# y statistics by bn_stats on VectorE, two rows loaded repeated, new engine orders with spare products, stores by halves

## The edit

- y's mean and variance come from two `bn_stats` and a `bn_aggr` on DVE, in place of sums gathered by the residual product and a square pass on ACT; POOL negates the mean and adds epsilon. The normalisation stays add, then multiply.
- The rows `inv_inter` and `s_down` are loaded to all 128 partitions by two transfers of their own, in place of a load to four partitions and a spread by DVE. POOL clears a shorter tile.
- The exponent's bias is a `tensor_scalar`, on POOL for tiles 0 and 1.
- All five orders are new: products of gate and up stand mostly on POOL, some transposed rows are kept by DVE, the check of weights of DVE goes to ACT and all checks stand further ahead; flag sum and judgement stand ahead of the last output steps; eight pairs of spare products are put into PE's order.
- Every tile is stored in two halves, tile 3's half 1 ahead of its half 0.

```diff
--- before.py
+++ after.py
@@ -20,6 +20,9 @@
 SCALE_MIN = 1e-8
 LIMIT = 10.0
 WARM_UP = 12
+SPARE = 2
+SPARE_IN_GATE = 8
+SPARE_IN_SCORE = 8
 LAID_OUT = 4
 QUADRANT = 32
 
@@ -32,49 +35,49 @@
 
 
 LOADS = """
-x0_half:0 x0_half:1 x:1 ctx_t:0 smooth_rows:0 other_rows:0 x:2 ctx:0 ctx_t:1 ctx_t:2 x:3 ctx:1 ctx:2 w_gate:0
-ctx_t:3 w_gate:1 ctx:3 w_up:0 w_up:1 w_down:0 w_down:1
+x0_half:0 x0_half:1 x:1 ctx_t:0 other_rows:0 smooth_rows:0 x:2 ctx:0 ctx_t:1 x:3 ctx:1 ctx_t:2 w_gate:0 ctx:2
+ctx_t:3 w_gate:1 ctx:3 w_up:0 w_up:1 s_down:0 w_down:0 w_down:1 inv_inter:0
 """
-LAST_HALVES = (0, 1)
-ADDED_BY_DMA = ()
+STORES = "half0:0 half1:0 half0:1 half1:1 half0:2 half1:2 half1:3 half0:3"
 DVE_ORDER = """
-x_stats0:0 x_stats1:0 x_mean:0 x_stats1:1 x_stats0:1 x_mean:1 spread_inv_gate:0 row_max:0 exp_bias:0 x_stats1:2
-spread_inv_up:0 exp_inv:0 x_stats0:2 x_mean:2 y_made0:0 y_made1:0 y_mean:0 spread_s_down:0 row_max:1 exp_bias:1
-y_var:0 spread_s_gate:0 x_stats0:3 x_t_kept0:2 exp_inv:1 x_stats1:3 x_mean:3 y_made0:1 most_up:0 row_max:2
-exp_bias:2 scale_up:0 inverse_up:0 y_made1:1 y_mean:1 most_gate:0 spread_inv_inter:0 exp_inv:2 inverse_gate:0
-y_made0:2 y_made1:2 y_mean:2 spread_s_up:0 row_max:3 exp_bias:3 y_var:2 smoothed_up:1 most_gate:1 scale_gate:1
-inverse_gate:1 exp_inv:3 most_up:1 y_made1:3 scale_up:1 y_made0:3 y_mean:3 inverse_up:1 most_gate:2 gate_made:0
-scale_gate:2 inverse_gate:2 most_up:2 up_made:0 inverse_up:2 inter_made:0 inter_clipped:0 gate_made:1
-most_gate:3 scale_gate:3 inverse_gate:3 most_inter:0 up_made:1 most_up:3 inverse_inter:0 gate_made:2
-inverse_up:3 rounded_up:3 up_made:2 inter_made:2 inter_clipped:2 most_inter:1 scale_inter:1 inverse_inter:1
-gate_made:3 most_inter:2 scale_inter:2 inverse_inter:2 up_made:3 inter_made:3 inter_clipped:3 down_scaled0:0
-down_scaled1:0 most_inter:3 down_scaled0:1 inverse_inter:3 down_scaled1:1 down_scaled0:2 res_added1:1
-down_scaled1:2 down_scaled0:3 res_added1:2 down_scaled1:3 res_added1:3 checked:3 checks_summed:0 judged:0
+x_stats1:0 x_stats0:0 x_mean:0 x_stats1:1 x_stats0:1 x_mean:1 spread_inv_up:0 spread_s_up:0 row_max:0 x_stats1:2
+x_t_kept0:1 x_stats0:2 spread_inv_gate:0 exp_inv:0 x_mean:2 y_made1:0 spread_s_gate:0 row_max:1 y_stats1:0
+y_made0:0 y_stats0:0 y_aggr:0 x_stats0:3 exp_inv:1 x_stats1:3 x_mean:3 y_made1:1 y_stats1:1 y_made0:1 row_max:2
+exp_bias:2 y_stats0:1 y_aggr:1 most_up:0 most_gate:0 scale_up:0 scale_gate:0 exp_inv:2 inverse_up:0
+inverse_gate:0 y_made1:2 y_made0:2 y_stats1:2 row_max:3 exp_bias:3 y_stats0:2 y_aggr:2 most_gate:1 scale_gate:1
+inverse_gate:1 exp_inv:3 most_up:1 scale_up:1 y_made1:3 y_made0:3 inverse_up:1 y_stats0:3 y_stats1:3 most_up:2
+y_aggr:3 gate_made:0 inverse_up:2 most_gate:2 scale_gate:2 inverse_gate:2 q_kept_up:1 up_made:0 smoothed_gate:3
+gate_made:1 most_gate:3 scale_gate:3 inverse_gate:3 up_made:1 most_up:3 scale_up:3 inverse_up:3 gate_made:2
+most_inter:0 inter_made:1 inter_clipped:1 up_made:2 scale_inter:0 inverse_inter:0 q_kept_up:3 most_inter:1
+scale_inter:1 inter_clipped:2 gate_made:3 q_kept_inter:0 inverse_inter:1 up_made:3 most_inter:2 down_scaled0:0
+inter_clipped:3 inverse_inter:2 checks_summed:0 down_scaled1:0 most_inter:3 down_scaled0:1 inverse_inter:3
+down_scaled1:1 res_added1:1 judged:0 down_scaled0:2 down_scaled1:2 down_scaled0:3 down_scaled1:3 res_added1:3
+res_added0:3
 """
 ACT_ORDER = """
-x_centred:0 x_t_kept0:0 x_t_kept1:0 x_centred:1 exp_made:0 probs_t_kept:0 x_t_kept0:1 x_t_kept1:1 x_centred:2
-y_squared:0 exp_made:1 probs_t_kept:1 x_t_kept1:2 x_centred:3 exp_made:2 x_t_kept0:3 probs_t_kept:2 y_squared:1
-x_t_kept1:3 rounded_gate:0 y_squared:2 exp_made:3 probs_t_kept:3 q_kept_gate:0 q_kept_up:0 rounded_gate:1
-silu_loaded:0 y_squared:3 q_kept_gate:1 silu_made:0 rounded_gate:2 q_kept_up:1 rounded_up:2 q_kept_gate:2
-silu_made:1 rounded_gate:3 q_kept_up:2 q_kept_gate:3 silu_made:2 q_kept_inter:0 q_kept_up:3 checked:0
-silu_made:3 rounded_inter:2 q_kept_inter:1 checked:1 q_kept_inter:2 rounded_inter:3 q_kept_inter:3 checked:2
-checked:4 checked:5
+x_centred:0 x_t_kept1:0 x_t_kept0:0 x_centred:1 exp_made:0 probs_t_kept:0 x_t_kept1:1 x_centred:2 exp_made:1
+probs_t_kept:1 x_t_kept1:2 x_t_kept0:2 x_centred:3 exp_made:2 x_t_kept1:3 probs_t_kept:2 x_t_kept0:3 checked:0
+rounded_gate:0 rounded_up:0 exp_made:3 probs_t_kept:3 q_kept_up:0 q_kept_gate:0 rounded_gate:1 silu_loaded:0
+rounded_up:1 q_kept_gate:1 checked:1 rounded_up:2 silu_made:0 checked:2 q_kept_gate:2 q_kept_up:2 rounded_gate:3
+silu_made:1 q_kept_gate:3 silu_made:2 checked:3 rounded_inter:0 checked:4 silu_made:3 checked:5 q_kept_inter:1
+rounded_inter:2 q_kept_inter:2 rounded_inter:3 q_kept_inter:3
 """
 POOL_ORDER = """
-x_rstd:0 x_rstd:1 x_rstd:2 y_rstd:0 y_normed:0 smoothed_up:0 smoothed_gate:0 x_rstd:3 rounded_up:0 scale_gate:0
-y_var:1 y_rstd:1 y_normed:1 smoothed_gate:1 y_rstd:2 y_normed:2 smoothed_gate:2 smoothed_up:2 rounded_up:1
-y_var:3 y_rstd:3 y_normed:3 scale_up:2 smoothed_gate:3 smoothed_inter:0 smoothed_up:3 scale_inter:0 inter_made:1
-scale_up:3 rounded_inter:0 inter_clipped:1 smoothed_inter:1 smoothed_inter:2 rounded_inter:1 smoothed_inter:3
-res_added0:0 scale_inter:3 res_added1:0 res_added0:1 res_added0:2 res_added0:3
+x_rstd:0 exp_bias:0 x_rstd:1 exp_bias:1 x_rstd:2 y_rstd:0 y_normed:0 smoothed_up:0 smoothed_gate:0 y_rstd:1
+y_normed:1 x_rstd:3 smoothed_gate:1 smoothed_up:1 y_rstd:2 y_normed:2 smoothed_up:2 smoothed_gate:2 scale_up:2
+y_rstd:3 y_normed:3 rounded_gate:2 inter_made:0 smoothed_up:3 inter_clipped:0 smoothed_inter:0 rounded_up:3
+smoothed_inter:1 inter_made:2 smoothed_inter:2 rounded_inter:1 inter_made:3 scale_inter:2 smoothed_inter:3
+res_added0:0 scale_inter:3 res_added1:0 res_added0:1 res_added0:2 res_added1:2
 """
 PE_ORDER = """
-x_turned0:0 x_turned1:0 scored:0 x_turned1:1 x_turned0:1 probs_turned:0 attended0:0 attended1:0 scored:1
-x_turned0:2 x_turned1:2 probs_turned:1 attended0:1 scored:2 attended1:1 x_turned0:3 probs_turned:2 x_turned1:3
-attended0:2 attended1:2 scored:3 q_turned_up:0 q_turned_gate:0 probs_turned:3 attended0:3 attended1:3
-projected_gate:0 q_turned_gate:1 projected_up:0 q_turned_up:1 projected_gate:1 q_turned_gate:2 projected_up:1
-q_turned_up:2 projected_gate:2 q_turned_gate:3 projected_up:2 q_turned_inter:0 q_turned_up:3 projected_gate:3
-projected_up:3 lowered0:0 q_turned_inter:1 lowered1:0 q_turned_inter:2 lowered0:1 lowered1:1 lowered0:2
-q_turned_inter:3 lowered1:2 lowered0:3 lowered1:3 flag_summed:0
+warm:0 warm:1 x_turned1:0 x_turned0:0 warm:2 warm:3 warm:4 scored:0 warm:5 x_turned0:1 x_turned1:1
+probs_turned:0 warm:6 attended1:0 scored:1 attended0:0 x_turned0:2 probs_turned:1 x_turned1:2 attended1:1
+attended0:1 scored:2 x_turned1:3 x_turned0:3 probs_turned:2 warm:7 attended0:2 attended1:2 scored:3
+q_turned_gate:0 q_turned_up:0 probs_turned:3 attended1:3 attended0:3 projected_gate:0 q_turned_gate:1
+projected_up:0 q_turned_up:1 projected_gate:1 q_turned_up:2 q_turned_gate:2 projected_up:1 projected_gate:2
+q_turned_gate:3 projected_up:2 q_turned_up:3 projected_gate:3 q_turned_inter:0 projected_up:3 lowered0:0
+q_turned_inter:1 lowered1:0 lowered0:1 q_turned_inter:2 lowered1:1 flag_summed:0 lowered0:2 q_turned_inter:3
+lowered1:2 lowered0:3 lowered1:3
 """
 
 
...
@@ -212,6 +215,7 @@
                 where[s][t] = e
         signals = {s: {e: sem(f"{s}_{e}") for e in sorted(set(at.values()))}
                    for s, at in where.items() if s not in WITHOUT_STAGE_SIGNAL}
+        y_var_done, y_negated = sem("y_var_done"), sem("y_negated")
         x_var_done, x_pow_done = sem("x_var_done"), sem("x_pow_done")
 
         def signal(stage, n):
@@ -250,26 +254,14 @@
             t = n % TILES
             eng.wait_ge(*made("row_max", n))
             eng.wait_ge(*made("x_rstd", n))
-            eng.tensor_tensor(exp_bias[:, t, :], row_top[:, t, :], x_neg_rstd[:, t, :],
+            eng.tensor_scalar(exp_bias[:, t, :], row_top[:, t, :], x_neg_rstd[:, t, :], None,
                               ALU.mult).then_inc(signal("exp_bias", n), 1)
-
-        def mean_y(eng, n):
-            t = n % TILES
-            eng.wait_ge(*made("y_made0", n))
-            eng.wait_ge(*made("y_made1", n))
-            eng.tensor_scalar(y_neg_mean[:, t, :], y_sum[:, t, 0:1], y_sum[:, t, 1:2], -1.0 / D,
-                              ALU.add, ALU.mult).then_inc(signal("y_mean", n), 1)
-
-        def var_y(eng, n):
-            t = n % TILES
-            eng.wait_ge(*made("y_squared", n))
-            eng.tensor_scalar(y_var[:, t, :], y_sq[:, t, :], 1.0 / D, LN_EPS,
-                              ALU.mult, ALU.add).then_inc(signal("y_var", n), 1)
 
         def normalise_y(eng, n):
 
             t = n % TILES
             eng.wait_ge(*made("y_rstd", n))
+            eng.wait_ge(y_negated, n + 1)
             eng.tensor_scalar(yb[:, t, :], ys[:, t, :], y_neg_mean[:, t, :], y_rstd[:, t, :],
                               ALU.add, ALU.mult).then_inc(signal("y_normed", n), 1)
 
@@ -316,7 +308,7 @@
```

(128 more changed lines are left out.)

## The computation

```python
x = x + xattn(layernorm(x), ctx)        # per batch: x 128x1024, ctx 128x1024, f32
x = x + ffn(layernorm(x), ...)

def xattn(query, key):
    e = softmax(einsum('bqd,bkd->bqk', query, key))
    return einsum('bqk,bkd->bqd', e, key)

def dynamic_quant(x, inv_smooth):
    xs = x.astype(float32) * inv_smooth
    scale = maximum(max(abs(xs), axis=-1) / 127, 1e-8)
    return clip(round(xs / scale), -127, 127), scale

def ffn(x, ...):                         # w_* hold whole numbers, as f32
    x = x.astype(bfloat16)
    qg, sg = dynamic_quant(x, inv_gate)
    qu, su = dynamic_quant(x, inv_up)
    gate = (qg @ w_gate.T) * sg * s_wgate        # 1024 -> 512
    up = (qu @ w_up.T) * su * s_wup
    inter = clip(silu(gate) * up, -10, 10).astype(bfloat16)
    qi, si = dynamic_quant(inter, inv_inter)
    return (qi @ w_down.T) * si * s_wdown        # 512 -> 1024
```

## The kernel as it stood

| what | value |
|---|---|
| time, median of 3 (lowest to highest) | 81.27 us (81.17 to 81.71) |
| time of the profiled execution | 81.64 us |
| its span, first to last instruction, slowest core (core 3) | 79.8 us |
| busy share of PE, DVE, ACT, POOL | 78%, 76%, 60%, 60% |
| granted TensorE clock, mean of core 3 | 0.801 |
| DVE: spread of a row of 1024, of 512 | 1.35 us, 0.73 us |
| DVE: x aggregation, y mean, y variance, accumulator read of y | 0.21, 0.21, 0.14, 0.08 us |
| ACT: square of y | 1.15 us x4, and a read of 0.19 |
| ACT: q copy of 1024 columns, of 512 | 1.02 us, 0.60 us |
| POOL: product of gate and up, 128x512 | 1.27 us |
| store of 256 KB, issue to landing | 3.3 us |
| SP at the closing barrier, waiting for PE | 3.8 us |

### Its profile

One profiled execution on the slowest core, in us unless ns is written; L12 is line 12 of the kernel. 1 busy time (PEld: TensorE's weight loads), 2 busy tenths in 40 slices (PEclk: granted clock), 3 DMA queues, 4 the chain that ended last, 5 costly groups with the idle time before them and its releaser, 6 DMA issues.

```text
span 79.8 us, 1067 instructions; the slowest of 8 cores (77.1 to 79.8 us)
## 1 busy us (share of the span) xinstructions
PE 62.1 (78%) x318; PEld 38.3 (48%) x318; DVE 60.4 (76%) x127; ACT 48.0 (60%) x68; POOL 48.2 (60%) x56
## 2 busy tenths in 40 slices
PE   4998059979949979966999999969999999940000
PEld 4996059937828643953353555333643534300000
DVE  3960544597997899989999579998898998998100
ACT  6135250265665089657999963496796776999000
POOL 6822040004089997999999994999771499980000
PEclk9999955579988888888888888888888888888755
DMA  1998999999999999999983000000000000769200
GB/s 22 270 152 248 288 260 371 343 306 349 343 277 345 291 316 355 349 316 357 328 283 168 21 8 0 0 0 4 0 0 0 0 0 6 314 263 373 95 12 0
DMA packets 3479, 14.84 MB, mean 186 GB/s; under 512 B 392, under 2 KB 392, under 8 KB 2696
## 3 DMA queue, kind: packets, MB, share of 16 engines
q1 hardware_dynamic: 3472, 14.76, 57.2%
HBM read 12.66 MB, written 2.10 MB: 185 GB/s over the span
## 4 chain that ended last, share of the span: by engine, by line
PE 32%; POOL 18%; DVE 13%; ACT 11%; DMA 11%; issue 6%; SPq 2%; DVEq 0%; ACTq 0%; POOLq 0%
DMA contexts<-ctx_t 11%; POOL contexts L281 8%; ACT junk_act L539 8%; PE score_ps L758 7%; PE wide_ps L828 7%; POOL yb L273 4%; PE wide_ps L771 4%; POOL y_rstd L455 3%; DVE inter_b L307 3%; PE up_ps L813 3%; PE turn_ps L746 3%; PE score_ps L813 3%; PE gate_ps L813 3%; DVE most L611 2%; PE turn_ps L784 2%
## 5 line engine op out<-in xcount | busy, mean ns | idle before, releaser
L281 POOL TENSOR_TENSOR contexts<-yb,smooth_all 128x1024 f32<-128x1024 bf16 x7 | 14.9, 2147 | 0.3
L758 PE MATMUL score_ps<-contexts,xnt 128*128 128x128 f32 x64 | 10.3, 330 | 3.1 <-DMA contexts<-ctx_t 3.1
L758 PEld LDWEIGHTS score_ps<-contexts,xnt 128*128 128x128 f32 x64 | 10.0, 242 | 5.1 <-DMA contexts<-ctx_t 3.3
L771 PE MATMUL wide_ps<-contexts,probs_t 128*128 128x512 f32 x16 | 9.2, 694 | 1.4 <-ACT probs_t L500 1.4
L611 DVE TENSOR_REDUCE most<-contexts 128x1 f32<-128x1024 f32 x8 | 9.7, 1208 | 0.7 <-POOL contexts L281 0.7
L539 ACT ACTIVATE junk_act<-w_f 128x2048 bf16<-128x2048 uint16 x5 | 9.5, 1906 | 0.2
L828 PE MATMUL wide_ps<-w_f,qi_t 128*128 128x512 bf16 x32 | 9.3, 434 | 0.1
L813 PE MATMUL gate_ps<-w_f,q_gate_t 128*128 128x512 bf16 x32 | 9.1, 434 | 0.2 <-DVE gate L633 0.2
L481 ACT ACTIVATE ys<-xs,x_mv 128x1024 f32<-128x1024 f32 x4 | 4.6, 1148 | 6.3 <-DVE x_mv L578 6.2
L445 POOL TENSOR_TENSOR x_var<-x_mv,eps 128x1 f32<-128x1 f32 x4 | 0.8, 190 | 12.2 <-DVE x_mv L578 12.2
L572 DVE BATCH_NORM_STATS2 x_st<-xs 128x6 f32<-128x512 f32 x8 | 5.2, 673 | 3.7 <-DMA xs<-x 3.7
(11 more groups left out here) (81 smaller groups left out, 125.4 us busy)
## 6 DMA issues: line engine op xcount, KB each, us to landing
contexts<-ctx_t SPq DMA_DIRECT2D x4, 512.0 KB, 10.2
contexts<-ctx SPq DMA_DIRECT2D x4, 512.0 KB, 14.0
w_f<-w_gate SPq DMA_DIRECT2D x2, 1024.0 KB, 18.9
w_f<-w_up SPq DMA_DIRECT2D x2, 1024.0 KB, 25.1
w_f<-w_down SPq DMA_DIRECT2D x2, 1024.0 KB, 28.6
xs<-x SPq DMA_DIRECT2D x3, 512.0 KB, 8.2
out<-xs SPq DMA_DIRECT2D x3, 512.0 KB, 2.7
xs<-x SPq DMA_DIRECT2D x2, 256.0 KB, 2.8
```

Source lines behind the costliest of these rows:

```text
L281: eng.tensor_tensor(smooth[which][:, t, :], yb[:, t, :], inv[which], ALU.mult).then_inc(signal("smoothed_" + NAMES[which], n), 1)
L758: last = pe.matmul(scores, xnt[:, t, c, :], cts[:, t, c, :], start=(c == 0), stop=(c == DC - 1))
L771: pe.matmul(wide_ps[h][:], probs_t[:, t, :], cs[:, t, half(h)], start=True, stop=True).then_inc(signal(f"attended{h}", n), 1)
```

## Measured

The kernel now needs 4.1% less time.

The changed kernel took 78.17 us, the median of 6 runs (77.83 to 80.35), against 81.29 us before on the same chip (81.17 to 81.85). The ratio is 0.9593, with a 95% interval of 0.9538 to 0.9647: faster by about 4%, or 3.3 us. The profiled execution took 77.83 us with a span of 75.9 us on its slowest core, core 2. The time of a run lies 1.8 to 1.9 us above its slowest core's span, and one core that ends late is enough to raise it. So I also give the span of the middle core (the mean of the 4th and 5th of the eight): 74.8 us, median of the 6 runs. The kernel before has 78.45 us in the 13 runs beside the first four experiments and 78.25 us in the 7 beside the last two.

The account below looks back on a forecast made before the run. DVE was taken to bound the kernel, with the weight-check flag as a second bound behind it. From 81.3 us: -2.5 at the end, -0.8 at the start, +0.2 in the middle, about 78.2 us, range 75.9 to 80.6.

Parts of the forecast that it names:

- the end: Behind the last residual half: checks and flag moved ahead of the last output steps, 2.5 us less in the sum.
- the start: PE's wait for the first context: spare products hold the clock for the scores, 0.8 of 1.8 us gained.
- the middle: Between start and end: DVE's net gain of 1.1 us against 1.3 us charged for POOL, +0.2 us.
- issue, landing and close: After the last residual half at 72.4 us: 0.44 for issue, 3.3 to land, about 0.7 to close, near 76.9.
- the flag's lag of 2.2: At the end: the flag's lag behind DVE, 2.2 us counted as firm out of 2.9 us less.
- DVE at 1.1 us less: Middle: DVE's net after shedding statistics, aggregations and copies of transposed rows and taking on other work, -1.1 us.
- charged 1.3 us for POOL: Middle: POOL takes two products and more small steps of y's statistics, charged at 1.3 us.
- three copies of transposed rows: Middle: DVE takes on these copies, 2.6 us by ACT's durations.
- product of gate and up: Middle: two leave DVE, averaging 1.43 us each, about 2.9; POOL takes them at 1.27 us each.
- exponent biases: Middle: two of them leave DVE, about 0.9 us less there.
- The statistics: Middle: DVE gains eight statistics of y at 0.67 us and four aggregations at 0.2, about 6.2 us.
- strongest way to the other side: DVE's y statistics and POOL's longer list delay four tiles, losing 4 us: 82.6 us; chance of slower overall 0.09.

Follow-up runs that it names:

- the first four experiments: Changed kernel with late flag work put back, 80.26 us; kernel before with early flag, 79.79; changed kernel without spare products, 78.66; with y squares on ACT, 79.04.
- the last two: Kernel before with early flag over two checks and spare products, 78.36 us; changed kernel with tiles 0 to 2 stored whole, 77.15 us.

## Review

### Why the prediction was right

The prediction gave 78.2 us, 3.1 us under before, and the kernel took 78.17 us. It was made of 2.5 us less at the end, 0.8 us less at the start and 0.2 us more in the middle. The main mechanism, at the end, is the one that the runs show. That the number fits to a tenth is luck: single executions went from 77.83 to 80.35 us, and errors of several terms cancelled. Below, the residual half is half of a tile's last sum, the flag is the word that says whether the second round of the FFN must run, and the middle core's span is the mean of the 4th and 5th of the eight.

**The main cause is the end.** The prediction said that the flag, made by the last weight checks, ended 2.2 us after DVE and that every engine read it before it could close. With four of the six checks, the sum and the judgement put back in their old places, the changed kernel took 80.26 us, its ratio to before 0.9859 in place of 0.9593: 2.2 us of the 3.3. Its end followed the last residual half by 7.4 us in place of 4.6, and 0.4 us of these 2.8 came back in a half that was ready earlier. The profiles of the two kernels show the same. Before, the span ended 7.3 us after the last residual half (median of the cores) and 4.6 to 5.4 us after the flag; in the changed kernel the flag is 5 us ahead of that half and the end follows the half by 4.6 us. The kernel before with an early flag over two of its six checks also ended 4.3 to 5.3 us after its last half, and its middle core gained 1.8 us (its time only 1.3, over 5 runs and with no interval). What closes the span changed as well: SyncE waited 3.8 us for PE at the barrier before, and waits for its own stores now. The prediction took 4.4 us for issue, landing and close; measured are 4.6, though not by the same terms, as the last issue took 1.34 us on the profiled core where 0.44 was assumed. By that working the end gives 2.9 us, of which the flag's lag of 2.2 was called firm; the 2.5 of the sum lies between the two without a reason, and 2.8 is what was measured.

**The start works as predicted, but its size is not pinned down.** The step said that PE's wait for the first context cost the clock, 3.78 us for scores that take 1.95, and that 0.8 of the 1.8 us would come back since transfers also pace the stretch. With spare products in that wait the scores took 1.95 to 2.05 us on all eight cores, at a granted clock of 1.00. With the spare products alone taken out of the changed kernel they took 3.38 to 3.78 us on seven of eight cores (3.50 us on the profiled core, after a wait of 2.38 us, at a granted clock of 0.54 from 12 to 14 us). That kernel took 78.66 us, about 1.1 us more by the ratios, whose intervals just touch. But in the profiles, whose median cores end only 0.5 us apart, its last residual half was 0.2 us later (70.5 us against 70.3), and the rest lay behind that half, where the end followed by 4.4 to 6.6 us in place of 4.3 to 5.1. In the old orders the same spares brought more: between two kernels with the early flag over two checks, without and with them, the last half went from 71.5 to 70.0 us. In the profile of the kernel before, the one core whose first scores took 2.05 us had its last half at 69.6 us, where the seven others, at 3.45 us or more, had it at 71.3 to 72.4. In the changed kernel without spares the one such core had it at 68.8 us and the others at 69.8 to 71.5.

Transfers did take part back in the changed kernel: 1.9 us earlier at the first row maximum became 1.1 us at the first y (the residual sum behind attention), and on four cores PE waited 0.33 to 1.20 us for the context's second form. The Trainium skill ("TensorE: Matmul & The Clock Gate", section "HAM oscillation — how this bites in real kernels") describes a kernel whose waits for transfers drop the clock so that work starts at the lower level. The traces here agree in the main, with 3.50 us after the bare wait of 2.38 us and 2.05 us after the one that held spare products; but in the kernel with the early flag and no spares one core waited 2.62 us and still took 2.05, so the length of the wait alone did not decide.

**The middle came out near nothing, but its terms were off.** The prediction set DVE at 1.1 us less and charged 1.3 us for POOL. DVE's busy time fell by 2.3 us, 60.4 to 58.1, from one profiled core to another, and POOL's rose by 0.9, 48.2 to 49.1. Its three copies of transposed rows took 0.67, 0.67 and 0.41 us, 1.75 in place of the 2.6 taken from ACT's durations for the same copies: an operation was priced on the wrong engine. And the product of gate and up, put at 1.27 us on POOL, took 2.24 us the first time (1.28 twice more), so moving it did not end its slow case. Of DVE's 4.3 us for three such products 0.8 were left with one, 3.5 less where 2.9 was taken, and the exponent biases fell from 1.8 to 0.4 us, 1.4 less where 0.9 was taken. The statistics cost what was said: eight at 0.69 us, 5.4 us. Between the first y and the last residual half the median core needed 54.1 us before and 53.7 after, 0.4 less where 0.2 more was forecast. Within it there is give and take: the first gate output gained only 0.5 us on before, the first down output 2.6, the last half 1.5. The prediction's strongest way to the other side, four tiles that lose 4 us in DVE's full stretch, did not happen by this number; its sum is also off, as 81.3 plus 4 less 2.5 is 82.8 and not 82.6.

**What the y statistics and the new orders are worth.** With the old orders and statistics, but with the early flag over two checks and the spare products, the kernel took 78.36 us (ratio 0.9642, 0.9439 to 0.9845, 4 runs), as fast as the whole change within that interval, and its last half was ready at 70.0 us against 70.3. The rest of the change thus brings nothing that shows beyond the four checks that this kernel left out, some 7.5 us of work on two engines. That it is needed to make room for them is likely but not shown, as the old orders were not run with all six checks ahead of the last output steps. With the y statistics put back on ACT as squares, the last half was ready at 69.8 us, no later than the 70.3 of the changed kernel. That kernel still took 79.04 us (ratio 0.9818, 0.9691 to 0.9945), since its end followed by 5.1 to 6.9 us. On its slowest core the eight issues of half stores ran 3.1 us past the last half, single ones up to 1.88 us. So it isn't shown that bn_stats on DVE brings time.

**What stays open.** The median issue of a store takes about 0.34 us, and in the kernel before none took over 0.35 us. In every other kernel here some took 1.4 us or more, up to 2.5 without the spares, and 1.4, 1.5 and 1.7 also in the three of them that stored three tiles whole. So half stores alone are not the cause, and the cause was not found. The 4.6 to 5.4 us between the flag and the end before the change were not taken apart either: in them the profile shows no compute instruction, only PE's sequencer as the last at the barrier and two transfers of instructions. With tiles 0 to 2 stored whole in the changed kernel the end followed by 4.3 to 4.8 us on every core and the kernel took 77.15 us, ratio 0.9574 (0.9405 to 0.9743), which is not told apart from the halves. Terms taken from different sets of runs carry some tenths of a us: they add up to 2.2 and 1.1 for a whole of 3.3, but that sum is not that exact. Nor was it taken apart which step of the new orders gives 2.1 us between the first gate output and the first down output and which gives 1.1 back behind it.

### What to carry to other kernels

Look first at what follows the last useful result: a test that all engines must read before they may end belongs ahead of the last outputs, and its passes into the idle time of earlier stages. A second kernel that leaves some of the passes out shows what making room for them costs. Take the price of an operation that changes engine from a row of the new engine, or bound it from both sides. Where TensorE waits for a first transfer, a few products that nobody needs can hold its clock if they fill enough of the wait (behind a bare rest of 2.46 us they did not), and only as much is won as the next transfer and the stages behind leave.

### What was not expected of the hardware

The same copy of a 128x1024 int16 tile out of PSUM, TensorE's output memory, to bf16 took DVE 0.67 us and ACT 1.02 us, and that of 512 columns 0.41 and 0.60 us (DVE and ACT rows of the changed kernel):

```profile
44.68 0.67 DVE L597 TENSOR_SCALAR q_up_t<-turn_ps 128x1024 bf16<-128x1024 int16 x1
```

```profile
33.87 1.02 ACT L481 ACTIVATE q_up_t<-turn_ps 128x1024 bf16<-128x1024 int16 x1
```

A product of two 128x512 f32 tiles took POOL 2.24 us in one place and 1.28 us in another:

```profile
46.49 2.24 POOL L299 TENSOR_TENSOR inter_b<-gate,inter 128x512 bf16<-128x512 f32 x1
...
56.02 1.28 POOL L299 TENSOR_TENSOR inter_b<-gate,inter 128x512 bf16<-128x512 f32 x1
```

Before the change DVE had 2.55 us for the same product at 46.46, while POOL ran a product of 2.15 us from 46.31. The slow POOL one, from 46.49, lies beside a 1.67 us product of DVE from 45.93. In both kernels the slow one had such a neighbour; that they slow each other was not tested by itself.

At the start DVE's cast of the identity matrix and POOL's clearing of the rows begin together, and in both kernels the cast ends within 0.1 us of the clearing, as if the shorter clearing of the change had shortened the cast too. First before (core 3), then after (core 2):

```profile
1.41 2.23 POOL L438 MEMSET other_all<- 128x2560 f32 x1
...
1.50 2.22 DVE L566 CAST ident_b<-ident 128x128 bf16<-128x128 f32 x1 [0.48 <-POOL ident L436]
```

```profile
1.42 0.95 POOL L412 MEMSET other_all<- 128x1024 f32 x1
...
1.50 0.94 DVE L529 CAST ident_b<-ident 128x128 bf16<-128x128 f32 x1 [0.48 <-POOL ident L410]
```

The cast took 2.22 to 2.23 us on all eight cores before and 0.94 after. No run changed the clearing alone. It was no part of the gain that shows, as DVE's next records start at the same 2.10 us in both.
